# Graph attention: keys times picked queries in one operation of 1024 columns per group of four slots

**Trace summary.** The page is one execution under the profiler, slowest core; times in us unless marked ns, Lnnn a source line. Parts: engine busy times, 40 slices in busy tenths (PEclk is TensorE's granted clock), DMA queues, the critical chain, the costliest instruction groups (busy, mean ns, idle before and its releaser), DMA issues. The chain is left out here.

```text
span 2586.5 us, 53121 instructions
## 1 busy us (share of the span) xinstructions
PE 2095.5 (81%) x10343; PEld 1511.7 (58%) x10344; DVE 1767.6 (68%) x3834; ACT 1406.2 (54%) x3610; POOL 1600.8 (62%) x1691
## 2 busy tenths in 40 slices
PE   9989999989989998998999995566676666656665
PEld 4566666656656666666888884444454444444443
DVE  5488888878888888886899995344444444444444
ACT  3556666666666666665555553444444444444443
POOL 2257777777777777771111114777777777777775
PEclk9999999999999999999999997888778778787788
DMA  7757777777777777772011112333333333333333
GB/s 222 234 174 244 241 240 242 242 237 239 240 239 235 245 239 237 238 239 81 29 41 34 39 40 70 107 107 113 111 111 111 112 111 111 110 110 113 111 111 91
DMA packets 167981, 400.94 MB, mean 155 GB/s; under 512 B 38844, under 2 KB 73643, under 8 KB 167791
## 3 DMA queue, kind: packets, MB, share of 16 engines
q0 software_dynamic: 106288, 327.65, 42.3%
q1 hardware_dynamic: 61503, 71.00, 8.8%
HBM read 370.08 MB, written 28.45 MB: 154 GB/s over the span
## 5 line engine op out<-in xcount | busy, mean ns | idle before, releaser
L1168 POOL DMA_INDIRECT kv<-kv_rows,stage x830 | 788.5, 950 | 327.9 <-issue 249.6
L1773 POOL DMA_INDIRECT r_buf<-x_rows,r_stage x783 | 746.4, 953 | 242.0 <-issue 221.9
L1920 PE MATMUL ps_mean<-r_buf,nodes 128*128 x1664 | 561.2, 496 | 384.6 <-SPq L1714 295.4
L1920 PEld LDWEIGHTS ps_mean<-r_buf,nodes 128*128 128x128 f32 x1664 | 389.1, 245 | 539.5 <-issue 474.1
L1855 DVE TENSOR_TENSOR nodes<-nodes,ps_mean 128x256 f32 x832 | 350.5, 421 | 491.7 <-PE ps_mean L1920 390.8
L1536 PE MATMUL ps_sum<-kv,hot_m 128*128 128x265 f32 x1664 | 526.2, 410 | 41.4 <-DVE ps_sum L1407 41.1
L1226 ACT ACTIVATE nodes<-ps_sum x832 | 327.5, 394 | 329.7 <-PE ps_sum L1536 223.2
L1797 ACT ACTIVATE nodes<-iota_f,neg_loc 128x128 f32<-128x128 f32 x832 | 264.7, 389 | 313.0 <-PE ps_mean L1920 308.2
L1520 PE MATMUL ps_q<-nodes,hot_t 128*128 x2496 | 370.2, 280 | 32.2 <-issue 22.7
L1520 PEld LDWEIGHTS ps_q<-nodes,hot_t 128*128 128x128 bf16 x2496 | 239.8, 96 | 191.5 <-issue 105.1
L1314 DVE TENSOR_TENSOR kv<-kv,ps_q 128x512 f32<-128x512 f32 x416 | 273.7, 679 | 102.2 <-PE ps_q L1520 99.7
(11 more groups left out here) (271 smaller groups left out, 2301.3 us busy)
## 6 DMA issues: line engine op xcount, KB each, us to landing
loc_all<-loc_rows SPq DMA_DIRECT2D x52, 512.0 KB, 5.5
kv<-kv_rows,stage POOLq DMA_INDIRECT x830
r_buf<-x_rows,r_stage POOLq DMA_INDIRECT x783, 2.7
kv_rows<-nodes SPq DMA_DIRECT2D x9, 1280.0 KB, 5.8
x_all<-in_x SPq DMA_DIRECT2D x24, 256.0 KB, 2.7
x_rows<-x_all POOLq DMA_DIRECT2D x24, 256.0 KB, 2.5
nodes<-in_xT SPq DMA_DIRECT2D x16, 320.0 KB, 7.3
out<-nodes SPq DMA_DIRECT2D x49, 96.0 KB
```

The costliest lines, as they stand in the source:

```text
L1168: pool.indirect_dma_start(out=kv[:, place(par, g), j, 0:2 * F], out_offset=None, in_=e.kv_rows[:, :], in_offset=bass.IndirectOffsetOnAxis( ...
L1773: pool.indirect_dma_start(out=r_buf[:, at * F:(at + 1) * F], out_offset=None, in_=e.x1_rows[:, :], in_offset=bass.IndirectOffsetOnAxis(ap= ...
L1920: pe.matmul(ps_sum[:, g % 2, j, :], hot[:, g % 2, j, :], r_buf[:, bass.ds(at * F, F)], start=True, stop=True).then_inc(summed, 1)
```

**Starting point.**

- time, median of 3 runs: 2586.71 us (2585.0 to 2587.95)
- the profiled execution, time: 2588.17 us
- the profiled execution, span: 2586.5 us
- TensorE (PE) busy: 2095.5 us, 81%
- VectorE (DVE) busy: 1767.6 us, 68%
- ScalarE (ACT) busy: 1406.2 us, 54%
- GpSimd (POOL) busy: 1600.8 us, 62%
- mean granted TensorE clock: 0.913 of full speed

**Task.**

```python
q = (feat @ Wq).reshape(N, H, D)
k = (feat_c @ Wk).reshape(N, H, D)
v = (feat_c @ Wv).reshape(N, H, D)
e = jnp.einsum('ehd,ehd->eh', k[edge_src], q[edge_dst]) / np.sqrt(H * D)
m = jax.ops.segment_max(e, edge_dst, num_segments=N)
p = jnp.exp(e - m[edge_dst])
z = jax.ops.segment_sum(p, edge_dst, num_segments=N)
a = p / z[edge_dst]
msg = v[edge_src] * a[:, :, None]
ft2 = jax.ops.segment_sum(msg, edge_dst, num_segments=N)
```

**Patch.** One operation multiplies the keys of all four slots by the picked queries of both halves. The semaphore that TensorE raises when picks are ready, and the one that VectorE raises when a multiply is done, now count groups in place of halves. The second half's multiply stood in a place of its own at two points of the order; there the whole operation stands where the first half stood.

```diff
-            def multiply_half(i, par, g, half):
-                if half == 0:
-                    dve.wait_ge(rows_in[place(par, g)],
-                                16 * GS * place_turn(i, par, g) + 16 * slots_in_group(group_no(i, par, g)))
-                dve.wait_ge(q_picked, 2 * group_no(i, par, g) + half + 1)
-                rows = kv[:, place(par, g), 2 * half:2 * half + 2, 0:F]
-                dve.tensor_tensor(rows, rows, ps_q[:, half], ALU.mult).then_inc(multiplied, 1)
+            def multiply_group(i, par, g):
+                n = group_no(i, par, g)
+                dve.wait_ge(rows_in[place(par, g)], 16 * GS * place_turn(i, par, g) + 16 * slots_in_group(n))
+                dve.wait_ge(q_picked, n + 1)
+                rows = kv[:, place(par, g), :, 0:F]
+                dve.tensor_tensor(rows, rows, ps_q[:].rearrange("p b j f -> p (b j) f"), ALU.mult).then_inc(multiplied, 1)
...
-                dve.wait_ge(multiplied, 2 * n + 2)
+                dve.wait_ge(multiplied, n + 1)
...
                     if left and g < last:
-                        multiply_half(*ahead(i, par, g, RING + 1), 0)
-                        multiply_half(*ahead(i, par, g, RING + 1), 1)
+                        multiply_group(*ahead(i, par, g, RING + 1))
                     weigh_group(i, par, g)
                 if left:
                     own_ends(*nxt)
                     spread_own(*nxt)
                 if left > 1:
-                    multiply_half(*following(i, par, 2), 0, 0)
+                    multiply_group(*following(i, par, 2), 0)
                 if left:
                     candidates(*nxt)
                     ends_max(*nxt)
                     maxima(*nxt)
-                if left > 1:
-                    multiply_half(*following(i, par, 2), 0, 1)
...
                 if left > 1:
-                    multiply_half(*following(i, par, 2), 1, 0)
-                    multiply_half(*following(i, par, 2), 1, 1)
+                    multiply_group(*following(i, par, 2), 1)
...
             def pick_half(i, par, g, half):
...
-                wait(pe, multiplied, 2 * n + half - 1)
+                wait(pe, multiplied, n)
...
-                mm.then_inc(q_picked, 1)
+                if half == 1:
+                    mm.then_inc(q_picked, 1)
```

More of the change, by code:

```diff
@@ L1418, in turn @@
                     score_group(0, 1, 0)
-                    multiply_half(0, 1, 1, 0)
-                    multiply_half(0, 1, 1, 1)
+                    multiply_group(0, 1, 1)
                 for g in range(1, RING):
@@ L1470, in _ @@
             for g in range(RING):
-                multiply_half(0, 0, g, 0)
-                multiply_half(0, 0, g, 1)
+                multiply_group(0, 0, g)
                 score_group(0, 0, g)
             own_ends(0, 0)
-            multiply_half(0, 1, 0, 0)
+            multiply_group(0, 1, 0)
             spread_own(0, 0)
-            multiply_half(0, 1, 0, 1)
             candidates(0, 0)
```

**Forecast.** TensorE and VectorE were taken to bound the attention laps together; lost overlap between halves makes each of 52 laps about 1.05 us longer, 55 us, less what other stalls hide: 53 us, so 2640 us, range 2618 to 2652 us.

**After the run.** Change in run time: +2.4%.

The changed kernel takes 2648.78 us (median of 4 runs, 2646.22 to 2650.52) against 2585.86 us of the kernel before, measured beside it: a ratio of 1.0241, with a 95% interval of 1.0228 to 1.0254. It is 63 us slower. Its profiled execution has a span of 2648.8 us.

What follows compares the result with a forecast made beforehand.

Steps and rivals of the forecast that it cites:

- the fixed cost saved by one operation in place of two: On VectorE, two multiplies back to back take 1.27 us, one operation of 1024 columns 1.21 us: little is removed.
- the fourth group's multiply: Began at 1001.71 on its first half; would wait for its picks' end, about 1002.85: 1.1 us later with its shorter operation.
- two new waits: Between TensorE and VectorE: next group's picks wait for the whole multiply, the multiply for all twelve picks; about 1.05 us a lap.
- the sums: Behind the picks at the lap's end: they start at 998.2 instead of 997.49, 0.7 us later.
- the path that the prediction took: From the lap's end: whole multiply, late picks, sums, fourth group's multiply, weighing, turning of scores; about 1.05 us a lap.
- The sum: Over the attention laps: each about 1.05 us longer, 52 laps give 55 us, 53 us after what other stalls hide.
- the handover at the lap's end: Whole multiply ends at 996.2 and next picks start about 996.3, where they had started at 995.11 beside the second half's multiply.
- The strongest way to the other side: If VectorE's busy time alone paced the lap, 208 pairs save 0.06 us each, some 12 us: 2575 us; faster had chance 0.04.

**Why the prediction was right, and its sum short.**

**What bounds the kernel here.** The prediction said that TensorE and VectorE bound the attention laps together, and that the fixed cost saved by one operation in place of two is small beside the overlap that is lost. That held. Making TensorE's picks wait for the whole multiply cost 11.5 us by itself, and making VectorE's multiplies wait for all picks cost 54 us by itself, both with two operations. In place of two multiplies of 1.27 us back to back, one takes 1.21 to 1.22 us; with two operations put back and the changed kernel's waits kept, the kernel took 2652.87 us, as slow as the changed one at 2648.78 us.

**The main cause.** The two PSUM banks of picked queries were two buffers. One semaphore count for both makes them one buffer of double size: TensorE can't refill either bank until the whole multiply has read both, and VectorE can't start until both are filled. An ordinary lap, one without a long pause, grew from 19.70 to 20.90 us, and the kernel by 63 us. With handover by halves put back for the second and the fourth group alone the kernel took 2590.14 us, so two joints a lap hold nearly all of the loss: the lap's end, where the second group's multiply stands, and the fourth group's multiply. In the lap that was compared, the picks at the lap's end started 9.30 us into the lap instead of 7.95; in the fourth group the multiply waited for the end of twelve picks where it had started on the first six. With halves at the lap's end alone the time was 2605.46 us, and 0.30 us a lap stayed.

**Which wait.** The prediction named two new waits, the picks' on the whole multiply and the multiply's on all twelve picks, and did not say which weighs more. With only the multiply waiting for all picks the kernel lost 54 us, with only the picks waiting for the whole multiply 11.5 us. The same 0.89 us of idle TensorE shows ahead of the picks in both, so its length doesn't tell the loss. With only the picks waiting, 0.47 us of it replaced a wait that stood behind the picks before, for the rescaling on VectorE, and the fourth group's multiply still began on time (14.52 us into an ordinary lap against 14.53). With only the multiply waiting, the rescaling itself came later, since both halves' multiplies stood ahead of it (the weighing started 0.59 us later into an ordinary lap), and the fourth group's multiply waited once more for its picks (0.47 us in one lap). With both waits, in the changed kernel, the sums followed right behind the late picks, which is the path that the prediction took.

The Trainium skill, on the page Perfetto Trace Analysis, section Optimizing Scalar/DVE Operations, says that grouping into larger operations can help if the engine is saturated, and that where VectorE isn't saturated but leaves gaps on other engines, breaking instructions up may let work end sooner. This case agrees with the second, as far as the halves are handed over one by one: VectorE was busy 87.88 of 100 us in the kernel before, and halves put back for two of four groups took the changed kernel from 2648.78 to 2590.14 us. Two operations with the whole handover kept took 2652.87 us.

**The sum.** The prediction gave 1.05 us a lap and 53 us in all, 2640 us. Measured were 63 us. In the lap that it was worked out from, the loss was 1.43 us. The term that was short is the handover at the lap's end: it let the picks start 0.1 us after the multiply's end, and the same lap of the changed kernel shows 0.27 us (the multiply ends at 1048.37 + 1.22 = 1049.59, the picks start at 1049.86). That is 0.17 of the missing 0.38 us; most of the rest is about 0.1 us each at the sums and at the fourth group's multiply, which start a little later than the sum let them. That lap also lost more than most: an ordinary one grew by 1.20 us. So for all laps the sum came nearer than for the lap that it was worked out from, and in that there was some luck. The prediction also left out the first groups: there picks and multiply run strictly one after the other, 3.35 us a group instead of 2.45, and put the first lap's maxima 5.3 us later, of which 1.4 us were there before the first picks (153.83 against 152.39 us).

**The strongest way to the other side** was that VectorE's busy time alone paces the lap, so that 0.06 us a pair comes back: 2575 us. In the changed kernel none of it could be seen. With halves kept at the two joints and single operations in the other two groups, nine early intervals were 0.10 us shorter than before, but an ordinary one took 19.75 us against 19.70 and the whole kernel 2590.14 us against 2584.77.

**What to carry to other kernels.**

Before two operations on two PSUM banks are merged into one, look at who fills and who empties the banks: the merge saves one fixed cost (0.06 us here) and turns a double buffer into a single one, which costs wherever producer and consumer hand over with no other work between (1.2 us a lap here, for four merges). If operations are to be merged, merge those whose next fill comes long after, and keep the halves where the handover is tight; here even that gained nothing in all (2590.14 us against 2584.77 of the kernel before). The length of an idle time isn't its price: TensorE stood idle for the same 0.89 us in a kernel that lost 0.19 us a lap and in one that lost 0.98 us, where the sums behind it still waited for VectorE. Follow the chain to the wait that ends last before pricing a gap.

**What was not expected of the hardware.**

The time from the end of a multiply in its row to the start of the picks that waited for it differed with the operation: 0.27 us behind one of 1024 columns (1001.62 to 1001.89 and 1049.59 to 1049.86 in the changed kernel), 0.17 and 0.16 us behind one of 512 (1052.44 to 1052.61 and 1004.26 to 1004.42, in the two kernels of two operations where picks wait for both). The medians of all such waits (42, 42 and 41 laps) are the same, 0.27, 0.17 and 0.16 us. So from the multiply's start to the picks' start one operation took 1.49 us and two took 1.45 us: on that path the merged operation saved nothing. Why the longer one is handed over later was not tried.
